# Who subtracts the last quarter of the expert weights: DVE behind the gate weights, or GpSimd

**Profile.** One profiled execution on the slowest core, in us unless ns is written; L12 is line 12 of the kernel. 1 busy time (PEld: TensorE's weight loads), 2 busy tenths in 40 slices (PEclk: granted clock), 3 DMA queues, 4 the chain that ended last, 5 costly groups with the idle time before them and its releaser, 6 DMA issues.

```text
span 128.4 us, 3590 instructions; the slowest of 8 cores (127.1 to 128.4 us)
## 1 busy us (share of the span) xinstructions
PE 117.2 (91%) x1264; PEld 97.6 (76%) x1264; DVE 100.3 (78%) x320; ACT 56.1 (44%) x152; POOL 40.9 (32%) x78
## 2 busy tenths in 40 slices
PE   6969999994999999999999999989997999979891
PEld 6958999992878878786878877778694988668660
DVE  0346997689588996998985999799797979994671
ACT  3011182672502109120434766283666678629800
POOL 0245889307065022300435900705070000100240
PEclk9999998899689999999999999999999999999999
DMA  4999999999700000000000000000000000000022
GB/s 103 201 284 308 289 325 304 377 327 352 274 25 5 0 0 3 3 0 0 5 0 5 0 0 5 5 3 0 0 5 0 0 5 5 5 0 5 0 82 82
DMA packets 3185, 10.89 MB, mean 85 GB/s; under 512 B 352, under 2 KB 1120, under 8 KB 2912
## 3 DMA queue, kind: packets, MB, share of 16 engines
q1 hardware_dynamic: 3168, 10.67, 26.7%
HBM read 10.14 MB, written 0.52 MB: 83 GB/s over the span
## 4 chain that ended last, share of the span: by engine, by line
PE 76%; DVE 9%; DMA 6%; issue 4%; SPq 2%; DVEq 1%; ACT 0%
PE bank L950 51%; PE bank L983 7%; DMA held<-data 6%; PE bank L993 6%; PE bank L1010 6%; PE bank L955 3%; PE bank L1000 2%; DVE b_wt L738 2%; SPq L319 2%; PE bank L1123 1%; PE bank L1074 1%; DVE c_yt L816 1%; DVE e_ty L788 1%; DVEq L301 1%; DVE e_smx L767 1%
## 5 line engine op out<-in xcount | busy, mean ns | idle before, releaser
L452 ACT ACTIVATE held<-bank 128x512 f32<-128x512 f32 x32 | 16.7, 607 | 11.0 <-PE bank L1000 10.8
L760 DVE SCALAR_TENSOR_TENSOR held<-bank,b_wt,held 128x256 f32<-128x256 f32 x32 | 15.3, 480 | 1.5 <-PE bank L950 0.3
L950 PE MATMUL bank<-held 128*128 128x128 f32 (+1 forms) x80 | 13.5, 315 | 1.3 <-DMA held<-data 1.3
L950 PEld LDWEIGHTS bank<-held 128*128 128x128 f32 x80 | 11.5, 204 | 2.0 <-DMA held<-data 1.5
L950 PE MATMUL bank<-we_h,b_th 128*128 128x512 f32 x32 | 11.6, 444 | 0.0
L950 PE MATMUL bank<-we_l,b_th 128*128 128x512 f32 x32 | 10.5, 410 | 0.0
L950 PE MATMUL bank<-we_h,b_tl 128*128 128x512 f32 x32 | 10.4, 407 | 0.0
L767 DVE TENSOR_REDUCE c_smx<-bank 128x4 f32<-128x512 f32 x16 | 10.1, 679 | 0.1
L767 DVE TENSOR_REDUCE e_smx<-bank 128x4 f32<-128x512 f32 x16 | 10.0, 678 | 0.1
L942 DVE SCALAR_TENSOR_TENSOR d_wx<-held,d_e 128x512 f32 x12 | 8.6, 741 | 1.8 <-issue 0.9
L950 PE MATMUL bank<-d_t,d_wx 128*128 128x128 f32 x64 | 8.9, 284 | 0.0
(11 more groups left out here) (168 smaller groups left out, 277.3 us busy)
## 6 DMA issues: line engine op xcount, KB each, us to landing
held<-data SPq DMA_DIRECT2D x1, 3072.0 KB, 25.8
held<-data SPq DMA_DIRECT2D x4, 512.0 KB, 11.5
held<-data SPq DMA_DIRECT2D x5, 256.0 KB, 9.0
held<-data SPq DMA_DIRECT2D x3, 384.0 KB, 8.2
held<-data SPq DMA_DIRECT2D x1, 1024.0 KB, 15.9
held<-data SPq DMA_DIRECT2D x1, 640.0 KB, 26.7
out<-e_out SPq DMA_DIRECT2D x4, 128.0 KB, 1.7
held<-data SPq DMA_DIRECT2D x1, 320.0 KB, 5.6
```

What stands on the lines that cost most here:

```text
L452: nc.scalar.activation(pt[s][g][:, :, :], tiles(psum(f"{s}_u{g}", t)), ACT.Exp).then_inc(sem[f"{s}_u.free"], 1)
L760: nc.vector.scalar_tensor_tensor(stream[t], psum(s[:4], t)[:, i * D:(i + 1) * D], b_wt[now][:, e:e + 1], stream[t], ALU.mult, ALU.add).the ...
L950: return nc.tensor.matmul(dst, lhs, rhs, start=k == 0, stop=k == last)
```

**Timings so far.**

- median of 3 runs: 129.76 us (129.67 to 130.63)
- the profiled execution: 130.19 us, span of its slowest core 128.4 us
- spans of the 8 cores: 127.1 to 128.4 us
- busy: PE, DVE, ACT, POOL: 117.2, 100.3, 56.1, 40.9 us
- chain that ended last: PE 76%, DVE 9%, DMA 6%

**Reference program.**

```python
gate = softmax(x @ Wg + bg)                      # 8 experts
topk_vals, topk_idx = top_k(gate, 2)
gate_sparse = ...                                # the two kept, divided by their sum
y = einsum('bsi,eoi->bseo', x, We) + be          # every expert's product
out = einsum('bseo,bse->bso', y, gate_sparse)
x = x + tanh(g_ffn[0]) * out
```

**Patch.** The step `we_lo3.0` leaves GpSimd's list, where it stood between `a_qa.3` and `b_ve.2`, and enters DVE's, between `b_w2.1` and `a_o.2`. The operation, its inputs, its output and its semaphores stay the same.

```diff
--- before.py
+++ after.py
@@ "dve" @@
         b_g0.0 b_g0.1 we_lo2.0 b_g1.0 b_g1.1 b_g2.0 b_g2.1 a_r.2 a_r.3 b_g3.0 b_g3.1 b_g4.0 b_g4.1 b_w0.0 b_w1.0 b_w0.1 b_w1.1
-        b_w2.0 b_w2.1 a_o.2 b_st.2 a_o.3 b_st.3 setup.0 b_be.0 b_ag.2 b_ag.3 setup_rows.0 b_lo.1 b_be.1 b_nm.2 b_nm.3 b_m0a.0
+        b_w2.0 b_w2.1 we_lo3.0 a_o.2 b_st.2 a_o.3 b_st.3 setup.0 b_be.0 b_ag.2 b_ag.3 setup_rows.0 b_lo.1 b_be.1 b_nm.2 b_nm.3 b_m0a.0
...
@@ "pool" @@
-        b_rs.1 a_qa.3 we_lo3.0 b_ve.2 b_ve.3 b_rs.2 b_rs.3 select.0 c_ve.0 c_rs.0 c_ve.1 c_rs.1 c_nm.1 c_ve.2 c_rs.2 c_nm.2 c_xb.0
+        b_rs.1 a_qa.3 b_ve.2 b_ve.3 b_rs.2 b_rs.3 select.0 c_ve.0 c_rs.0 c_ve.1 c_rs.1 c_nm.1 c_ve.2 c_rs.2 c_nm.2 c_xb.0
```

**Outcome.** The edit saved 1.4% of the run time.

The changed kernel took 128.25 us, the kernel before 129.88 us (medians of 5 runs each, side by side): ratio 0.9856, 95% interval 0.9821 to 0.9891. The forecast was 127.4 us, range 126.2 to 129.2.

A forecast was written before the change was run, and what follows sets the result against it. It took TensorE to bound the kernel: 1.84 us of its idle goes, perhaps also a clock dip worth 1.5 us, a gain of 1.84 to 3.3 us put at 2.4 us, giving 127.4 us, range 126.2 to 129.2.

The forecast's parts named there:

- the mechanism: At the gate weights b_wt, GpSimd's long subtraction holds up DVE; without it b_wt should end near 29.9, not 31.95.
- its rival: First b_wt long for its own reason, DVE's added 1.20 us delaying next batches: about 131.0 us; slower by over 1%: 0.05.
- 1.84 us of TensorE idle goes on every core: Before the transposes of b_wt: TensorE's wait from 30.28 disappears on all cores, worth 1.84 us.
- later work is bound by TensorE again and should simply move forward: After the transposes of b_wt: TensorE bounds all later work, which starts earlier by what was gained.
- TensorE's need of its result: TensorE takes the subtracted quarter only behind transposes, biases and two other products, so it shouldn't wait for it.
- the residual behind it: DVE's residual after the added subtraction of about 1.20 us can start near 31.1, 1.0 us earlier than before.
- the clock dip at 1.5 us: TensorE at half speed for some 3 us, from 33 to 36 us on the slowest core; may go, worth 1.5 us.
- The 2.4 us of the prediction: Gain expected on the slowest core after the change, put between 1.84 and 3.3 us.

The follow-up runs named there:

- the other form: The kernel before, with b_wt made by scalar_tensor_tensor instead of tensor_scalar and the subtraction left on GpSimd: 126.48 us, ratio 0.9732.

**Why the prediction was right in direction and range, and too high in gain.**

The forecast gain was 2.4 us, the measured one 1.6 us.

**The main cause.** GpSimd's long subtraction (2.34 us) ran beside DVE's tiny tensor_scalar for the gate weights, and DVE got that instruction out only when GpSimd was done: 2.43 us for 128x8 elements that take 0.28 us elsewhere. TensorE waited for it. The change takes the overlap away; the time fell from 129.88 to 128.25 us. That the overlap is the cause was shown from both sides. With a GpSimd operation of the same size put back on unrelated data, the changed kernel took 129.81 us, ratio to the kernel before 0.9998; with the subtraction left on GpSimd but started behind the gate weights the ratio was 0.9757. With the operation put back at full size the pair of b_wt took 2.56 us beside GpSimd's 2.34 us, and at half size 1.48 us beside 1.26 us: 1.08 us less in both. (That 129.81 us so nearly equals the kernel before is partly chance, as DVE's own subtraction came on top.)

The Trainium skill, SBUF — State Buffer, section "Who interferes with whom", has DVE and GpSimd share a pair of SBUF ports that one of them gets for its whole instruction while the other is blocked, with tensor_scalar among the operations that can contend. By the same section a DVE instruction with at most one SBUF input, outside the modes that use both ports, doesn't contend. The traces agree: b_wt ends when GpSimd does, and with GpSimd's subtraction behind the gate weights the residuals (one input from PSUM, 0.47 us) and the statistics (0.43 us) pass inside it at their usual length. On the order they agree only in part: the section gives the ports to whoever issues first, and by the trace's starts GpSimd is 0.10 us ahead of b_wt on cores 0 to 3 before, but 0.04 to 0.07 us behind it on cores 4, 5 and 7, where b_wt is held all the same. That the ports are what the two compete for was not tested by a run; the overlap was.

**Right: the mechanism, and its rival.** The prediction read the long b_wt as DVE being held, and named as the way to the other side that b_wt might be long for a reason of its own. It wasn't: the longest b_wt went from 2430 to 293 ns on core 7.

**Mis-sized: "1.84 us of TensorE idle goes on every core".** Cores 4 to 7 waited 1.8 us. Cores 0 to 3 had a granted clock of 0.81 there in both kernels, their product ended 1.1 us and not 0.7 us after the first b_wt started, and they waited only 1.3 us. Nor is the wait what a core gains: from the first b_wt to TensorE's first transposition of stage c, cores 0 to 3 gained 1.5 to 1.8 us, core 4 1.7 us and core 6 1.4 us.

**Wrong: "later work is bound by TensorE again and should simply move forward".** Before the change that held on two cores of eight, the two whose TensorE clock had dipped to 0.50. On the other six the chain that ended last ran through DVE from about 35 us on, and TensorE's wait for b_wt reached it through the biases' product: on core 4 DVE waited 0.55 us for that product before and not at all after, and this step moved from 5.01 to 3.36 us after the first b_wt. These 1.65 us are all that core 4 had gained at stage c (17.09 to 15.43 us). After the change the chain is DVE's from there on, on all eight cores, and on cores 4 to 7 the handed-over subtraction lies on it with its full 1.22 us. With a second subtraction of 1.22 us on DVE the time from b_wt to stage c rose by 1.0 to 1.15 us on all eight cores, and the kernel took 129.25 us beside 128.3 us: nothing more could be added to DVE for free. The prediction weighed the subtraction against TensorE's need of its result and against the residual behind it, which on core 7 did start 1.0 us earlier as it said, and took everything later as TensorE's.

**Too dear: the clock dip at 1.5 us.** Half speed for 3 us is 1.5 us of TensorE's time, but TensorE wasn't the only engine that had work to finish. Cores with the same idle, with and without the dip, differ by 0.5 to 1.0 us with the hold put back (18.0 to 18.5 against 17.5 us), and by 0.9 to 1.2 us in the kernel before (17.96 and 18.07 against 16.83 and 17.09 us).

**Where the slowest core went.** The gain on the slowest core, 1.7 us of span, isn't any one core's gain. Core 7, the slowest before, gained 2.9 us, part of it the dip. Core 1, the slowest after, had no dip to lose: it gained 1.6 us between b_wt and stage c and lost 1.4 us ahead of it, where the first b_wt came at 30.52 and not at 29.09 us. That start varies from core to core and from execution to execution (28.7 to 31.5 us among the cores when the changed kernel was measured again); what moves it wasn't tried. The 2.4 us of the prediction assumed that the slowest core keeps what the work at the change gives it.

**What to carry to other kernels.**

Look for small DVE instructions with a longest duration many times their shortest: a hold by GpSimd shows as busy time, not as idle, and the chain blames the victim. If a long GpSimd operation overlaps it, the better cures here left the work where it is: start GpSimd's operation behind the small step (ratio 0.9757 here) or change the small instruction's form (0.9732), rather than move the work onto DVE (0.9856). These ratios come from different chips, and by an estimate from the time of this stretch the move onto DVE would reach about 0.979 on the chip of the other two, so the distance between them is smaller than it looks. Nor is it shown that the other form can't be held: its second b_wt started 0.05 us ahead of GpSimd's operation. Before adding work to an engine, ask which engine will lead once the wait is gone, and read the chain on more than the slowest core: here it was one of two that differed from the rest.

**What the runs showed of the hardware that was not expected.**

- A start just ahead didn't save the instruction. On core 7 before, the first b_wt starts at 29.55 by the trace, GpSimd's operation at 29.61, and b_wt is the one held. With a start 0.12 us ahead (core 6 before) or 0.19 us ahead (the hold put back) the first b_wt got through and the second was held.
- The hold works the other way too. In the kernel before, core 7, two tiny GpSimd operations beside a DVE subtraction with two SBUF inputs take 1.22 us instead of 0.54 us:

```profile
20.17 1.19 DVE L637 TENSOR_TENSOR we_l<-held,we_h 128x1024 fp32r<-128x1024 f32 x1
20.33 1.22 POOL L370 TENSOR_TENSOR b_rstd<-b_mv,held 128x1 f32<-128x1 f32 x2
```

```profile
36.29 0.54 POOL L370 TENSOR_TENSOR b_rstd<-b_mv,held 128x1 f32<-128x1 f32 x2 [4.34 <-DVE b_mv L654]
```

- Two SBUF inputs alone didn't get a DVE instruction held. In the kernel before, core 0, two tensor_tensors with both inputs in SBUF start 0.87 and 1.08 us after a GpSimd tensor_scalar of 1.23 us and take 0.29 and 0.28 us, their usual length (the longest of 32 such on the eight cores takes 0.37 us). What sets this pair of operations apart from the held ones wasn't tried.

```profile
81.25 1.23 POOL L381 TENSOR_SCALAR d_xn<-held,d_mv,d_rstd 128x256 f32<-128x256 f32 x1
...
82.12 0.49 DVE L803 TENSOR_TENSOR c_zy<-c_ty,c_rz 128x128 f32<-128x128 f32 x2
```

- With the hold put back, the same 1.94 us of TensorE idle was followed by the 1.2 GHz level (0.50) on four of eight cores and not on the other four, in one execution. In the three other kernels profiled on that chip, with an idle of at most 0.9 us there, no core's granted clock fell at all between 32 and 39 us.
